# A graph-network kernel on one core: the order of steps on every engine written as one table per slot

## What was changed

The general tables (one for the graph that owns the slot, one for the other) and the rule that begins tiles are replaced by one table for each of the 12 slots and two for the very first ones. Every step has a new place, and `begin` is now a step with a place of its own, so that PE may add up a tile before it begins later ones. In the long slots the `cols`, `split` and `max` of the other graph's next pass, which stood at places 14 to 25.5, stand for the most part among the attention tiles of the slot; `take` of the first half stands at 6.833 and no longer at 10. In the first slots the transposes and projections of graph 0 stand among its masks. At the end of slot 11 the maxima of the next pair's graph stand in one block behind tile 15. Masks of the next pair move from slot 7 and slot 10 to other slots. Two waits of DVE are added. The work of each step is unchanged.

```diff
+    "first": [
+        ("tr", 0, (0, 0), "A-1.962 P-1.968"),
+        ("mask", 0, (0,), "D-1.958"),
+        ("proj", 0, (0, 0), "A-1.923 P-1.935"),
+        ("mask", 0, (1,), "D-1.917"),
+        ("proj", 0, (0, 1), "A-1.885 P-1.903"),
+        ("split", 0, (0, 0), "D-1.875"),
...
+        ("max", 0, (0, 1, (6, 7)), "D-1.208"),
+        ("rr", 0, (0,), "A-1.038 P-1.194"),
+        ("row_term", 0, (0,), "D-1.167"),
+        ("mask", 1, (0,), "D-1.125"),
+        ("tr", 1, (0, 0), "A-0.5 P-1.097"),
...
...
-    "own_layer": [
-        ("take", ("att", "{a}", 0), "D10"),
-        ("stats", ("att{a}", 0), "D10"),
-        ("norm", ("att{a}", 0), "D12 G10"),
-        ("take", ("att", "{a}", 1), "D17"),
-        ("stats", ("att{a}", 1), "D18"),
-        ("norm", ("att{a}", 1), "D20 G18"),
-        ("tr", ("ffn{l}", 0), "D15 A15 P12"),
-        ("tr", ("ffn{l}", 1), "D21 A21 P18"),
-        ("b2", ("{l}", 0), "G18"),
-        ("b2", ("{l}", 1), "G22"),
-        ("take", ("ffn", "{l}", 0), "D24"),
-        ("stats", ("ffn{l}", 0), "D25"),
-        ("norm", ("ffn{l}", 0), "D26 G25"),
...
-    "slots_3_to_6": [
-        ("take", ("ffn", "{l}", 1), "D2"),
-        ("stats", ("ffn{l}", 1), "D2"),
-        ("norm", ("ffn{l}", 1), "D5 G2"),
-        ("cols", ("{a}", (0, 1)), "D14"),
-        ("cols", ("{a}", (2, 3)), "D14"),
-        ("cols", ("{a}", (4, 5)), "D16"),
-        ("cols", ("{a}", (6, 7)), "D16"),
-        ("split", ("{a}", 0), "D14.5"),
-        ("rows", ("{a}", 0), "A21 P18.5"),
-        ("t", ("{a}", 0), "A22 P19.5"),
-        ("s8", ("{a}", 0), "A24 P20"),
-        ("max", ("{a}", 0, (0, 1)), "D22"),
-        ("max", ("{a}", 0, (2, 3)), "D23"),
-        ("max", ("{a}", 0, (4, 5)), "D22"),
-        ("max", ("{a}", 0, (6, 7)), "D21"),
-        ("split", ("{a}", 1), "D16"),
-        ("rows", ("{a}", 1), "A19 P17"),
-        ("t", ("{a}", 1), "A24 P22"),
-        ("s8", ("{a}", 1), "A24 P22"),
-        ("max", ("{a}", 1, (0, 1)), "D23.5"),
-        ("max", ("{a}", 1, (2, 3)), "D25.5"),
-        ("max", ("{a}", 1, (4, 5)), "D25.5"),
-        ("max", ("{a}", 1, (6, 7)), "D25.5"),
-        ("row_term", ("{a}",), "D25.5"),
...
+    "slot_3": [
+        ("take", 0, ("ffn", 0, 1), "D-0.5"),
+        ("norm", 0, ("ffn0", 1), "D2.667 G0.06"),
+        ("stats", 0, ("ffn0", 1), "D1.5"),
+        ("rows", 0, (2, 0), "A2.333 P2.286"),
+        ("split", 0, (2, 0), "D2.333"),
+        ("s8", 0, (2, 0), "A2.667 P2.429"),
+        ("t", 0, (2, 0), "A4.5 P2.571"),
+        ("cols", 0, (2, (6, 7)), "D4.5"),
+        ("cols", 0, (2, (4, 5)), "D6.167"),
+        ("rows", 0, (2, 1), "A6.25 P6.375"),
+        ("max", 0, (2, 0, (2, 3)), "D6.333"),
+        ("t", 0, (2, 1), "A6.5 P6.5"),
+        ("split", 0, (2, 1), "D6.5"),
+        ("s8", 0, (2, 1), "A6.75 P6.625"),
+        ("max", 0, (2, 0, (4, 5)), "D6.667"),
+        ("take", 1, ("att", 1, 0), "D6.833"),
+        ("norm", 1, ("att1", 0), "D10.667 G7.06"),
+        ("stats", 1, ("att1", 0), "D8.5"),
+        ("b2", 1, (0, 0), "G10.06"),
+        ("max", 0, (2, 1, (2, 3)), "D10.333"),
+        ("tr", 1, ("ffn0", 0), "D13.25 A11.5 P10.5"),
+        ("max", 0, (2, 1, (4, 5)), "D11.5"),
+        ("max", 0, (2, 0, (6, 7)), "D13.5"),
+        ("max", 0, (2, 0, (0, 1)), "D13.75"),
+        ("max", 0, (2, 1, (6, 7)), "D14.071"),
+        ("max", 0, (2, 1, (0, 1)), "D14.143"),
+        ("row_term", 0, (2,), "D14.214"),
+        ("take", 1, ("att", 1, 1), "D14.286"),
+        ("stats", 1, ("att1", 1), "D14.357"),
+        ("norm", 1, ("att1", 1), "D14.429 G16.06"),
+        ("tr", 1, ("ffn0", 1), "D14.5 A21.5 P20.333"),
+        ("take", 1, ("ffn", 0, 0), "D14.571"),
+        ("stats", 1, ("ffn0", 0), "D14.643"),
+        ("norm", 1, ("ffn0", 0), "D14.714 G23.06"),
+        ("cols", 1, (2, (0, 1)), "D14.786"),
+        ("cols", 1, (2, (2, 3)), "D14.857"),
+        ("split", 1, (2, 0), "D14.929"),
+        ("b2", 1, (0, 1), "G20.06"),
+        ("rr", 0, (2,), "A25.5 P24.333"),
+        ("rows", 1, (2, 0), "A31.5 P30.75"),
...
     "slot_11": [
...
+        ("mean", 2, (0,), "D14.923 A14.7 P12.857"),
+        ("rr", 2, (0,), "A14.8 P13.5"),
+        ("max", 2, (0, 0, (6, 7)), "D14.077"),
+        ("max", 2, (0, 0, (2, 3)), "D14.154"),
+        ("max", 2, (0, 1, (0, 1)), "D14.231"),
+        ("max", 2, (0, 0, (0, 1)), "D14.308"),
+        ("max", 2, (0, 1, (2, 3)), "D14.385"),
+        ("max", 2, (0, 1, (4, 5)), "D14.462"),
+        ("tr", 3, (0, 0), "A18.333 P14.5"),
+        ("max", 2, (0, 1, (6, 7)), "D14.538"),
+        ("max", 2, (0, 0, (4, 5)), "D14.615"),
+        ("row_term", 2, (0,), "D14.692"),
+        ("scale", 1, (7,), "D14.769"),
+        ("diag", 2, (), "D14.846"),
+        ("l3", 1, (), "D18.2 A14.9"),
...
+BEGIN = {
+    "first": "-1.161 -1.129 -1.065 -1.032 1.667 2.5 3.5 4.5 6.25 6.375 6.875 8.75 9.5 10.667 11.667 12.5",
...
+    "slot_0": "-1.833 -1.667 -1.333 -1.167 1.667 2.25 2.5 3.5 6.25 6.375 6.875 8.75 9.5 10.667 11.667 12.5",
...
+    "slot_3": "-2.5 -1.75 -1.5 -0.5 1.5 2.143 2.714 2.857 6.125 6.25 6.75 6.875 9.5 10.25 10.75 12.5 13.5 14.333 14.667 16.5 17.5 18.5 19.5 20.667 22.333 22.667 23.5 24.667 25.5 26.5 27.5 28.5",
...
+    "slot_10": "-1.778 -1.667 -1.333 -1.222 0.2 0.4 2.5 2.75 4.2 4.4 6.5 6.75 8.4 8.6 10.333 10.667",
...
+        pair, s = divmod(k, len(PAIR))
+        name = ("first", "second")[k] if k < 2 else f"slot_{s}"
+        steps = planned(name, 2 * pair) + (planned(f"weights_{s}", 0) if pair == 0 and f"weights_{s}" in PLAN else [])
+        table += [(start + at_[engine], s) for s, at_ in steps if engine in at_]
+        if engine == "P":
+            table += [(start + float(x), ("begin", g, start + n)) for n, x in enumerate(BEGIN[name].split())]
         start += TILES * len(passes)
-    table += [(start + at_[engine], s) for s, at_ in planned("tail", GRAPHS - 1) if engine in at_]
+    for name in ("slot_0", "slot_1"):
+        table += [(start + at_[engine], s) for s, at_ in planned(name, GRAPHS) if engine in at_]
     return sorted(table, key=lambda entry: entry[0])
...
-def begin_place(T):
-
-    _, kind, i = PASSES[T // TILES]
-    n = T % TILES
-    if T < 3:
-        return 0
-    if kind == "ffn":
-        return T - (FFN_AHEAD[n] if n < len(FFN_AHEAD) else 3)
-    if i == 5:
-        return T - (COLUMNS_AHEAD[n] if n < len(COLUMNS_AHEAD) else 3)
-    short = len(SLOTS[slot_of(T - n - 1)][1]) == 1
-    ahead = SHORT_AHEAD if short else LONG_AHEAD
-    return T - (ahead[n] if n < len(ahead) else 3)
-
-
-FFN_AHEAD = (1, 1, 2, 2)
-COLUMNS_AHEAD = (2,)
-LONG_AHEAD = (3,)
-SHORT_AHEAD = (1, 2)
...
@@ -1013,6 +1235,8 @@
                             spread(name, g, *rest, pick_s, 1 - rest[1], s8_ps, s8_made)
                         if name == "rr":
                             row_term(g, *rest)
+                        if name == "begin":
+                            begin(g, *rest)
 
                     def wait_bank(T):
 
@@ -1118,15 +1342,13 @@
                                              start=(k == 0), stop=(k == KC - 1))
                         last.then_inc(tile_done, 1)
 
-                    begun = [0]
+                    def begin(g, T):
+
+                        _, kind, i = PASSES[T // TILES]
+                        (score_base if kind == "att" else hidden)(T, g, i, T % TILES)
 
                     def tile(T, g, kind, i, n):
 
-                        while begun[0] < ALL_TILES and begin_place(begun[0]) <= T:
-                            B_ = begun[0]
-                            bg, bkind, bi = PASSES[B_ // TILES]
-                            (score_base if bkind == "att" else hidden)(B_, bg, bi, B_ % TILES)
-                            begun[0] += 1
                         if kind == "ffn":
                             contract(T, n)
                         elif i == 5:
@@ -1284,6 +1506,8 @@
 
                     def score_columns(g, a, chunks):
 
+                        if a == 1:
+                            dve.wait_ge(p_made, TILES * (pass_index(g, "att", 0) + 1))
                         for c in chunks:
                             for k in range(2):
                                 lag(dve.tensor_tensor_reduce(junk[:, k, 0:D], moving(g, a)[:, c, 0:D], score_v[:, a - 1, k, :], 1.0, 0.0,
@@ -1314,6 +1538,8 @@
                             dve.wait_ge(s8_made, at(s8_made, "s8", g, a, half))
                         else:
                             dve.wait_ge(t_made, at(t_made, "t", g, a, half))
+                        if a == 0:
+                            dve.wait_ge(mask_made, at(mask_made, "mask", g, chunks[-1]))
                         m = u8((mask if a < 5 else maskT)[g % 2])
                         for c in chunks:
                             col = c * N + half * HALF
```

More of the change, by code:

```diff
@@ new lines @@
+    "second": [
+        ("split", 0, (1, 0), "D0.5"),
+        ("cols", 0, (1, (6, 7)), "D2.5"),
+        ("rows", 0, (1, 0), "A3.5 P2.75"),
+        ("cols", 0, (1, (4, 5)), "D2.75"),
+        ("t", 0, (1, 0), "A5.5 P3.333"),
```

(245 more changed lines are left out.)

678 lines of the change are left out of this document (319 added, 359 removed), and 10 rows, old and new, of the table BEGIN.

## The computation

```python
def attention(h, scores_i, scores_j, adj, values):          # all passes but the last
    e = leaky_relu(scores_i[:, :, None] + scores_j[:, None, :], 0.2)
    return softmax(where(adj == 0, -1e9, e), axis=2) @ values

# x: (8, 1024, 256), adj: (8, 1024, 1024)
x = layernorm(x + elu(attention(..., adj, x @ W0)))                       # att 0
y = x
for l in range(3):                                                        # att 1..3, ffn 0..2
    h = layernorm(y + attention(..., adj or identity, y)) * g1 + beta1
    y = layernorm(h + gelu(h @ W1[l] + b1[l]) @ W2[l] + b2[l]) * g2 + beta2
x = layernorm(x + y)
x = layernorm(x + elu(attention(..., adj, x)))                            # att 4
x = layernorm(x + leaky_relu(softmax(where(adj > 0, e, -9e15), axis=1) @ (x @ W3), 0.2))  # att 5
```

## Baseline

| | |
|---|---|
| median of 3 runs | 3792.45 us (3787.23 to 3794.86) |
| the profiled execution | 3792.48 us, its span 3790.7 us |
| PE busy | 3417.6 us, 90% of the span |
| DVE busy | 2693.8 us, 71% |
| ACT busy | 1348.4 us, 36% |
| mean granted TensorE clock | 0.97 of full speed |

### One profiled run, no edit

One profiled execution on the slowest core, in us unless ns is written; L12 is line 12 of the kernel. 1 busy time (PEld: TensorE's weight loads), 2 busy tenths in 40 slices (PEclk: granted clock), 3 DMA queues, 4 the chain that ended last, 5 costly groups with the idle time before them and its releaser, 6 DMA issues. The chain is left out here.

```text
span 3790.7 us, 47281 instructions
## 1 busy us (share of the span) xinstructions
PE 3417.6 (90%) x16372; PEld 2449.4 (65%) x16372; DVE 2693.8 (71%) x8258; ACT 1348.4 (36%) x2340; POOL 287.0 (8%) x214
## 2 busy tenths in 40 slices
PE   3899999998889999998788999999888899999986
PEld 2567676666666777666565677666665667766665
DVE  3677676786677766777758776678766877767876
ACT  2433333334443333323453333333344333333343
POOL 0000010100000100110000100011000000001100
PEclk9999999999999999999999999999999999999998
DMA  4200101011100000011110000001010000000000
GB/s 123 73 1 1 34 1 34 1 67 34 34 12 1 1 23 1 34 34 35 45 34 1 1 23 1 34 1 67 1 56 23 1 1 23 1 23 1 1 1 23
DMA packets 49789, 85.52 MB, mean 23 GB/s; under 512 B 5744, under 2 KB 36880, under 8 KB 49552
## 3 DMA queue, kind: packets, MB, share of 16 engines
q1 hardware_dynamic: 49552, 82.50, 6.6%
HBM read 70.96 MB, written 11.53 MB: 22 GB/s over the span
## 5 line engine op out<-in xcount | busy, mean ns | idle before, releaser
L1063 PE MATMUL acc<-feat,p 128*128 128x258 f32 x4096 | 1019.1, 395 | 38.2 <-DVE feat L1409 16.1
L1063 PEld LDWEIGHTS acc<-feat,p 128*128 128x128 f32 x4096 | 804.5, 198 | 215.4 <-issue 64.4
L1493 DVE SCALAR_TENSOR_TENSOR xt<-s_row,n8t,vu 128x512 f32<-128x512 f32 x768 | 561.3, 746 | 391.4 <-PE vu L1042 290.1
L1209 ACT ACTIVATE p<-xt,st 128x512 f32<-128x512 f32 x640 | 453.9, 721 | 1074.0 <-DVE xt L1493 1060.4
L1117 PE MATMUL acc<-w,p 128*128 128x256 f32 x3072 | 726.6, 379 | 5.5 <-DVE x_cur L1411 5.4
L1117 PEld LDWEIGHTS acc<-w,p 128*128 128x128 f32 x3072 | 582.6, 190 | 117.0 <-issue 8.9
L1320 DVE CUSTOM_DVE_ANT_0 junk<-t_row,mask 128x512 bf16<-128x512 f32 x640 | 402.2, 686 | 189.8 <-ACT t_row L1176 189.4
L1104 PE MATMUL vu<-yT,w1h 128*128 128x512 f16 x1536 | 458.1, 380 | 7.0 <-issue 4.8
L1230 POOL TENSOR_TENSOR rstd<-vare,neg_half 128x4 f32<-128x4 f32 x160 | 174.3, 1089 | 3389.0 <-DVE vare L1371 3389.0
L1037 PE MATMUL vu<-maskT,ident_big 128*128 128x512 fp8e4 x768 | 300.3, 391 | 108.7 <-DVE xt L1493 95.7
L1218 ACT ACTIVATE p<-vu,b1c 128x512 f32<-128x512 f32 x384 | 262.2, 683 | 305.8 <-PE vu L1104 303.9
(11 more groups left out here) (142 smaller groups left out, 3404.4 us busy)
## 6 DMA issues: line engine op xcount, KB each, us to landing
adj_sb<-in_adj_dram SPq DMA_DIRECT2D x64, 512.0 KB, 4.2
w<-in_L_gnn_W_dram SPq DMA_DIRECT2D x12, 1024.0 KB, 7.9
x_in<-in_x_dram SPq DMA_DIRECT2D x8, 1024.0 KB, 5.5
out_dram<-x_cur SPq DMA_DIRECT2D x16, 512.0 KB, 2.9
w1h<-w_split SPq DMA_DIRECT2D x9, 512.0 KB, 3.2
w1l<-w_split SPq DMA_DIRECT2D x9, 512.0 KB, 4.2
adj_sb<-in_L_gnn_W_dram SPq DMA_DIRECT2D x3, 1024.0 KB, 6.6
w_split<-w1h SPq DMA_DIRECT2D x3, 512.0 KB, 2.6
```

The source lines that it names most:

```text
L1063: last = pe.matmul(acc[:, c, 0:R], p32[:, s, c * P:(c + 1) * P], moving(g, a)[:, j, :], start=(j == 0), stop=(j == NC - 1 and a not in (0, ...
L1209: act.activation(p32[:, s, :], xt[:, A % RING, :], ACT.Exp, bias=t_j).then_inc(p_made, 1)
L1493: dve.scalar_tensor_tensor(out=xt[:, A % RING, :], in0=s8_row[g][:, half * HALF:(half + 1) * HALF], scalar=n8t[g][:, j:j + 1], in1=vu[:, T ...
```

## On the chip

The edit saved 5.4% of the run time.

The changed kernel takes 3587.21 us (median of 4 runs, 3583.10 to 3598.11) and the kernel before 3793.3 us (3787.23 to 3794.86): ratio 0.9464, 95% interval 0.9440 to 0.9488, so about 206 us less. The profiled execution has a span of 3587.1 us. PE is busy 3366.2 us of it and idle 221 us, against 3417.6 and 373 us before.

The account below looks back on a forecast made before the run. PE was taken to bound the kernel, busy 3417.6 of 3790.7 us, so only idle time could move. Sum: 3792 - 80 - 15 - 5 + 30 = 3722 us; predicted 3720 us, range 3630 to 3805.

Parts of the forecast that it names:

- three named waits: PE stops at tile begins (95.7 us), for scaled columns (37.1) and the row term (27.8); about half expected back, 80 us.
- the sign of the long slots: The 24 long slots were forecast to grow, by 1.3 us each, 30 us in all.
- 15 at the start: First tiles of the kernel: transposes and projections placed among the masks should save about 15 us.
- 5 of clock: Whole kernel: shorter idle time should bring back a little granted clock, some 5 us.
- The price at the half pass: Long slots, after tile 7: PE waits for the first half's take, one xt and one exp; 1.3 us each, 30 us.
- The rival: Begins nearer use let DVE's maxima bursts reach PE, 1.5 us at some 72 half-pass boundaries; about 3830 us; slower 0.21.

## Review

### Why the prediction was wrong

It foretold faster, 3720 us within 3630 to 3805; the kernel takes 3587 us. The direction was right; 70 us were foretold and 206 came. (A pair of graphs takes 12 slots. Slots 0, 1 and 8 to 11 are short: one attention pass, 16 tiles. Slots 2 to 7 are long: attention and feed-forward, 32 tiles. Beside the tiles of a slot runs the chain of steps that makes the other graph's next pass ready, and DVE takes each half of a finished pass out of acc.)

**The main cause of the 206 us is the order of the chain to the next pass in the short slots, with tiles begun late enough for it.** Cut at the slots, the 24 short slots went from 1447.5 to 1285.1 us, 162 us less. Before, DVE did most of the sixteen row maxima of the next pass in the last four tiles of a slot, and PE stood up to 5.6 us for the row term behind them. Now, in slots 9 and 10, half of them run early in the slot, the masks moved from slot 10 to slot 9, the second half of a pass is taken ahead of the next slot's tiles, and its first transposes and projections stand at the end of the slot before. With these steps of the last attention pass put back in slots 8 to 10, begins left late, the kernel took 3757.2 us (+170). With only the maxima put back in two of the twelve slots it took 3637.9 us (+51); with only the take put behind the next tiles 3607.7 us (+21); with only the masks put back 3601.8 us (+15). These three touch only slots 8 to 10 and the step from slot 0 to slot 1, and their shares do not simply add. Slots 8 to 10 give 84 of the 162 us. For the 79 us of slots 0, 1 and 11 the cause is taken by likeness and not shown: what the early transposes and projections are worth alone, and which step shortened slot 11 (70.4 to 58.2 us in one pair), was not tried. Slot 11 kept its gain with tiles begun early.

**Neither the order nor the late begins do it alone.** The prediction put the gain at half of three named waits of PE, 161 us in all, the wait at a begin above all. With all other steps in their new places but tiles begun as early as before, the kernel took 3760.5 us: 173 us of the gain are lost, 115 of them in long slots, where the maxima now stand among the tiles; the short slots kept 104 of their 162 us. With late begins and the old chain in slots 8 to 10 it took 3757.2 us, and those three slots were 194.7 us long in the second pair, 21 us longer than in the kernel before. So in those slots the old, bunched maxima need a long lead, and the new order is held up by one. The old order everywhere with late begins was not run.

**The step that failed: the sum over three named waits, and the sign of the long slots.** It had 80 us back from the three named waits, 15 at the start, 5 of clock, and 30 us lost in the long slots. The three waits fell from 160.6 to 52.9 us, 108 us and not 80, and 94 of it in the short slots. The other idle time of the short slots, which the sum left as it was, fell by some 35 us (an estimate: all idle time there fell from 236 to 113 us, or to some 106 with the missing records put in). It is many small waits; not all fell, as PE's wait for ACT to copy the transposed masks is still there, some 20 us in the short slots. The clock gave 30 us. And the long slots, put at 30 us more, took 25 us less: at 55 us that is the largest single error.

**The clock was undersized.** 5 us were forecast. TensorE stood at the lower of its two levels, 1.2 GHz, for 225 us before and 154 us after; PE was busy in 178 and 119 us of that, and half of such time is what 2.4 GHz would have saved, 89 and 60 us as an estimate. So about 30 us of the gain are clock, all of it in short slots: slots 8 to 11 of the second pair had a mean granted clock of 0.93 to 0.97 and have 1.00. Falls come with stalls, but not with every one: when the maxima were put back, the clock of slot 10 went from 1.00 to 0.94 with the same work, and when only the masks were, it stayed at 1.00 though PE idled 8.2 us there. The Trainium skill, in TensorE: Matmul & The Clock Gate, Part 1, says that the slow level is the default and that activity lifts it. The kernel before agrees: at the end of the wait of 5.63 us for the row term and behind it (1815 to 1820 us) the clock was 0.50, and eight matmuls into acc that began in it took 2.69 us, where the next eight, back at 1.00, took 1.90 us.

**The price at the half pass was there, and the long slots gained all the same.** 1.3 us in each of 24 long slots, 30 us in all, were forecast as a loss, as PE would wait for take, xt and exp behind tile 7. In slot 4 PE idles 1.33 us there, but for the copied rows (0.77 us) and for xt at two begins (0.56 us), so the size was met in part by luck. With slots 3 to 6 laid out as before and the rest new, slots 3 to 5 took 269.1 us and not 276.3 us, 2.4 us per slot in one pair; in slots 4 and 5 some 1.6 us of it each are clock. What was missed is that the border slots, 2 and 7, were not full. Slot 7 was 103.3 us long in the second pair, and PE waited there for xt at the begins for 23.9 us over the four pairs; it is 96.5 us long now and waits 7.8 us. Over the four pairs slot 7 gave 28 us and slot 2 gave 8 us, while slots 3 to 6 lost 10 us. And the old slot 6 in front of the new slot 7 cost more than slots 3 to 5 saved, 3612.2 us in all.

**The start came as forecast.** 15 us were forecast from transposes and projections among the masks; the first tile is added up at 77.4 and not at 93.2 us, 15.8 us earlier. No run moved these steps alone.

**The rival did not come.** It said that bursts of maxima would reach PE through the shorter lead and make 3830 us. The burst does reach PE when it is put back (+6.6 us in each of two slots), but the new tables break it up in slots 9 and 10.

### What to carry to other kernels

Where engines do their lists in order, an order and the lead with which tiles are begun are one decision: each half of this change alone, in the places where it was tried, lost most of the gain. Size such a change from the idle time of every stretch that is not full, and not only from the largest named waits: here the three named waits gave 108 us, and all else together (smaller waits, the clock) the other 96. Spread the work that a slot's end depends on over the slot before adding lead, and look at the borders: a slot that gives up a step gets shorter and its neighbour longer. And place a step that reads what a DMA brings where the data have landed: DVE stood 53.8 us for the adjacency before and 10.5 us now, and with only the masks put back 21.6 us, in a kernel 14.6 us slower.

### What the runs showed that was not expected

- A mixture can be worse than both of its parents: slots 8 to 10 of the second pair took 173.7 us (old chain, early begins), 151.1 us (new, late) and 194.7 us (old, late; with some of ACT's steps sooner behind PE's than before). DVE does a maximum and an xt in the order of its list, 0.69 and 0.75 us each, whatever PE waits for: twelve maxima and one xt ran ahead of the row term for which PE stood 5.6 us. The Trainium skill, in DVE: scalar operands, raw-bit mode, write accounting and state across instructions, section 5, calls DVE's queue one in-order queue; the timelines here agree.
- The lower clock costs only where PE works. The Trainium skill, in TensorE: Matmul & The Clock Gate, Terms, puts the penalty at the time at the reduced clock times the share of missing pulses; as an estimate by that page this would be 113 and 77 us here. Counting only the time in which PE was busy, the traces give 89 and 60 us, an estimate too. One pair of slots bears the second count out: two neighbouring long slots with the same 1.84 us of PE idle took 90.85 us at a clock of 1.00 and 92.44 us at 0.98, 1.6 us more, where half of the busy time at the lower level is 1.7 us.
